# Local attention with keys and values kept in SBUF, tokens i and 34+i on one tile, and the weighted sum on TensorE

## The edit

Tile i holds tokens i and 34+i, so that the six tokens of a query pair are six neighbouring tiles. Their keys and values stay in a ring of ten slots in SBUF, which ScalarE fills from PSUM; nothing of them goes through memory. Tokens 34 and 35 are also needed as the right neighbours of the lower half, and tokens 32 and 33 as the left neighbours of the upper half: one extra tile (`hh`) supplies the latter, a kept copy (`later`) the former. Six slots that wrap around the ring make two instructions out of one. VectorE only multiplies the values, in the order (token, head, channel); TensorE sums the six with an identity as the moving operand, which also turns the result. The scores of pair j are computed ahead of the values of pair j-1, and these ahead of the additions of pair j-2. The loops are unrolled. One embedding tile per pair is made instead of two.

```diff
+EMB = (0, 17, 16, 1, 18) + tuple(range(2, 16))
+HALO = 2
+SLOTS = 10
+LAST = NT - 1
+
+
+def turn_of(i):
+
+    return i if i < HALO else i + 1
+
+
+def tile_of(a):
+
+    return a if a < HALO else None if a == HALO else a - 1
+
+
+def new_tiles(j, ahead):
+
+    return [i for i in (2 * j + ahead, 2 * j + ahead + 1) if i < LAST]
+
+
+def embeds_before(i):
+
+    if i is None:
+        return 3
+    return 2 if i < 2 else 5 if i == 2 else 4 + i // 2 if i < 32 else 3
+
+
+def pieces(j):
+
+    first = 2 * j % SLOTS
+    n = min(KV6, SLOTS - first)
+    return [(0, n, first)] + ([(n, KV6, 0)] if n < KV6 else [])
+
+
+def norm_of(i):
+
+    return 0 if i == LAST else i + 1
...
-            def load_w(j, s, last=False):
-
-                sp.wait_ge(a_st[0], 32 * (j + 2))
-                sp.wait_ge(a_st[1], 32 * (j + (1 if last else 2)))
-                apart(sp)
-                need(sp, w_done, j - 1)
-                apart(sp)
-                for h in range(2):
-                    sp.dma_start(kvw[s][h * B:(h + 1) * B], qkv_v[:, bass.ds(4 * j + 2 * h, KV6), D:3 * D])\
-                      .then_inc(w_in[s], 16)
...
+            def gather(i):
+
+                j, q = i // 2, i % 2
+                pe.wait_ge(w_av, j + 1)
+                pe.wait_ge(a_xnT, turn_of(min(2 * j + 7, LAST - 1)) + 1)
+                need(pe, l_oT, i - 1)
+                for c in range(KC):
+                    for k in range(KV6):
+                        last = pe.matmul(psT[q][:, c * 128:(c + 1) * 128], wval[:, q, k, c * 128:(c + 1) * 128], ident[:],
+                                         start=(k == 0), stop=(k == KV6 - 1))
+                last.then_inc(l_tr, 1)
...
+            for j in range(WT + 2):
+                if j == 2:
                     pe.wait_ge(s_const, 16 * len(CONSTS))
-                if not (isinstance(j, int) and j < 1):
-
-                    pe.wait_ge(a_h0, min(2 * j + 8, ET) if isinstance(j, int) else (2 * j + 8 if patches else ET))
-                    l_part(j - 1, 1 - s)
-                for n in range(normed):
-                    turn(2 * j + 6 + n, n)
-                for n in range(normed):
-                    project(2 * j + 6 + n, n)
-                for n in range(patches):
-                    embed(2 * j + 8 + n, n)
-            steps(pe, step)
-            l_part(WT - 1, 0)
+                done = [2 * (j - 2), 2 * (j - 2) + 1] if j >= 2 else []
+                for i in done:
+                    gather(i)
+                for i in new_tiles(j, 4):
+                    turn(turn_of(i), j)
+                for i in new_tiles(j, 4):
+                    project(turn_of(i))
+                if j + 7 < len(EMB):
+                    embed(j + 7, j)
+                for i in done:
+                    l_project(i)
...
+            def qkv_out(a):
+                s, i = a % 2, tile_of(a)
+                ps = bank[4 + 2 * s]
+                act.wait_ge(a_mm, a + 1)
+                if i is None:
+                    act.copy(kv[B:2 * B, 0, :], ps[0:B, :])
+                    act.copy(kv[B:2 * B, 1, :], ps[B:2 * B, :]).then_inc(a_qkv, 1)
+                    return
+                need(act, w_qk, i // 2 - 1)
+                act.copy(qs[i // 2 % 2][:, i % 2, :], bank[5 + 2 * s][:, 0:D])
+                if i < 2:
+                    act.copy(later[0:B, i, :], ps[B:2 * B, :])
+                need(act, w_av, (i - 8) // 2 + 1 if i >= SLOTS else 0)
+                act.copy(kv[:, (i + 2) % SLOTS, :], ps[:, :]).then_inc(a_qkv, 1)
...
+            for j in range(WT + 3):
+                if 2 <= j < WT + 2:
+                    l_turned(2 * (j - 2))
+                    l_turned(2 * (j - 2) + 1)
+                for i in new_tiles(j, 4):
+                    a_turned(turn_of(i))
+                if j < WT:
+                    w_exp_tile(j)
+                for i in new_tiles(j, 4):
+                    qkv_out(turn_of(i))
+                if j == 3:
+                    l_norm(LAST, hh)
+                if j >= 3:
+                    l_norms(j - 3)
+                if j == WT - 2:
+                    act.wait_ge(w_av, WT - 3)
+                    for n in range(2):
+                        last = act.copy(kv[0:B, (LAST + n + 2) % SLOTS, :], later[0:B, n, :])
+                    last.then_inc(w_edge, 1)
+                if j + 7 < len(EMB):
+                    h0_out(j + 7)
+                for i in new_tiles(j, 6):
+                    a_norm(turn_of(i))
...
+            def w_scores(j):
                 cw.tile(j)
-
-                dve.wait_ge(w_in[s], ((j - s) // 2 + 1) * 64 if isinstance(j, int) else (j - s) * 32 + 64)
-                kk = kvw[s][:, :, 0:D]
-                pv = prod.rearrange("p (q k n) -> p q k n", q=2, k=KV6)
-                cw(v.tensor_tensor(pv, qw[s].unsqueeze(2).to_broadcast([128, 2, KV6, D]),
-                                   kk.unsqueeze(1).to_broadcast([128, 2, KV6, D]), ALU.mult))
+                if j == 0:
+                    dve.wait_ge(s_ring, 1)
+                if j == WT - 1:
+                    dve.wait_ge(w_edge, 1)
+                dve.wait_ge(a_qkv, turn_of(min(2 * j + 3, LAST - 1)) + 1)
+                for lo, hi, first in pieces(j):
+                    shape = [128, 2, hi - lo, D]
+                    last = v.tensor_tensor(prod[:, :, lo:hi, :], qs[j % 2].unsqueeze(2).to_broadcast(shape),
+                                           kv[:, first:first + hi - lo, 0:D].unsqueeze(1).to_broadcast(shape), ALU.mult)
+                last.then_inc(w_qk, 1)
+                dve.wait_ge(w_qk, j + 1)
                 cw(v.tensor_reduce(sc[:].rearrange("p q h k -> p q k h"),
-                                   prod.rearrange("p (q k h d) -> p q k h d", q=2, k=KV6, h=H), AX.X, ALU.add))
-
...
-                need(dve, l_tr, 2 * j - 2)
+                need(dve, l_tr, 2 * j)
                 for q in range(2):
-                    pq = prod[:, q * KV6 * D:(q + 1) * KV6 * D].rearrange("p (h d k) -> p h d k", h=H, d=HD)
-                    vv = kvw[s][:, :, D:2 * D].rearrange("p k (h d) -> p h d k", h=H)
-                    wv_ = w6[:, q * H:(q + 1) * H, :].unsqueeze(2).to_broadcast([128, H, HD, KV6])
-                    last = v.tensor_tensor(pq, vv, wv_, ALU.mult)
-                cw(last)
-                v.tensor_reduce(ow[s][:].rearrange("p q n -> p (q n)"),
-                                prod.rearrange("p (n k) -> p n k", k=KV6), AX.X, ALU.add).then_inc(w_o, 1)
-                dve.wait_ge(w_o, j + 1)
-                dve.sem_inc(w_done, 1)
-            def step(j, s, normed, patches):
-                def l_adds():
-                    if not (isinstance(j, int) and j < 1):
-                        l_add(2 * j - 2, 0)
-                        l_add(2 * j - 1, 1)
-
-                def stats():
-                    if isinstance(j, int) and j == 6:
-                        dve.wait_ge(a_txt, 32)
-                    for n in range(normed):
-                        i = 2 * j + 6 + n
-                        a_stats(i, n, i < ET if isinstance(j, int) else patches > 0)
-
-                w_tile(j, s, l_adds, stats)
-            steps(dve, step)
-            l_add(2 * WT - 2, 0)
-            l_add(2 * WT - 1, 1)
-
-            cl.tile(NT - 1)
-            l_stats(NT - 1, 0)
+                    for lo, hi, first in pieces(j):
+                        weight = w6[j % 2][:, q * H:(q + 1) * H, lo:hi].rearrange("p h k -> p k h").unsqueeze(3)
+                        last = v.tensor_tensor(wval[:, q, lo:hi, :].rearrange("p k (h d) -> p k h d", h=H),
+                                               kv[:, first:first + hi - lo, D:2 * D]
+                                               .rearrange("p k (h d) -> p k h d", h=H),
+                                               weight.to_broadcast([128, hi - lo, H, HD]), ALU.mult)
+                last.then_inc(w_av, 1)
...
+            for a in range(7):
+                a_stats(a)
+            dve.wait_ge(s_const, 16 * len(CONSTS))
+            for j in range(WT + 2):
+                if j < WT:
+                    w_scores(j)
+                for i in new_tiles(j, 6):
+                    a_stats(turn_of(i))
+                if j < WT:
+                    w_sums(j)
+                if 1 <= j <= WT:
+                    w_values(j - 1)
+                if j == 2:
+                    dve.wait_ge(a_text, 32)
+                    l_stats(LAST)
+                if j >= 2:
+                    l_add(2 * (j - 2))
+                    l_add(2 * (j - 2) + 1)
...
-        return [4 * (i // 2) + i % 2 + 2 * h if i < NT - 1 else i * 2 + h for i in range(tiles) for h in range(2)]
+        return [i + 34 * h if i < LAST else i * 2 + h for i in range(tiles) for h in range(2)]
```

More of the change, by code:

```diff
@@ L254, in program @@
         region_b = [mem, ab[1]]
+        usl = [carve(ab, 128, 2, D) for s in range(2)]
+        hh = carve(ab, 128, D)
         xin = [carve(ab, 128, PC, 128) for s in range(2)]
@@ L261, in program @@
```

(222 more changed lines are left out.)

238 lines of the change are left out of this document (64 added, 174 removed).

## The computation

```python
def _L0_attn_ref(x, w_qkv, w_out, b_out):      # ks = 4, stride = 2, heads = 16
    W = (L - ks) // stride + 1
    idx = jnp.arange(W)[:, None] * stride + jnp.arange(ks)[None, :]
    qkv = x[:, idx] @ w_qkv
    q, k, v = jnp.split(qkv, 3, axis=-1)       # each reshaped to (B, W, ks, heads, hd)
    dots = jnp.einsum('bwqhd,bwkhd->bwhqk', q, k) * scale
    attn = jax.nn.softmax(dots, axis=-1)
    o = jnp.einsum('bwhqk,bwkhd->bwqhd', attn, v).reshape(B, W, ks, C)
    o = o @ w_out + b_out
    return jnp.zeros_like(x).at[:, idx.reshape(-1)].add(o.reshape(B, W * ks, C))

h = _L0_tok_ref(x, W_lin, b_lin, class_token, position_embeddings)   # patches @ W_lin + bias + positions
h = jnp.concatenate([h, txt], axis=1)
h = h + _L0_attn_ref(_layernorm(h, axis=-1), w_qkv, w_out, b_out)
h = h + _L0_ffn_ref(_layernorm(h, axis=-1), ...)    # causal attention, then top 2 of 8 experts
```

## Where the time went without the edit

| | |
|---|---|
| time, median of 3 (lowest to highest) | 1632.44 us (1631.14 to 1633.38) |
| the profiled execution, its span | 1634.56 us, 1632.8 us |
| PE, DVE, ACT, POOL busy over the span | 1380.4, 1251.8, 905.8, 453.9 us |
| first score product on DVE | 60.2 us |
| last sum of weighted values on DVE | 444.05 to 447.40 us |

### One profiled run, no edit

The page is one execution under the profiler, slowest core; times in us unless marked ns, Lnnn a source line. Parts: engine busy times, 40 slices in busy tenths (PEclk is TensorE's granted clock), DMA queues, the critical chain, the costliest instruction groups (busy, mean ns, idle before and its releaser), DMA issues.

```text
span 1632.8 us, 31537 instructions
## 1 busy us (share of the span) xinstructions
PE 1380.4 (85%) x9638; PEld 1208.2 (74%) x9638; DVE 1251.8 (77%) x2563; ACT 905.8 (55%) x2498; POOL 453.9 (28%) x614
## 2 busy tenths in 40 slices
PE   6778776766369999996850999999999999999997
PEld 4455443333259888885740999999999999999997
DVE  0478999999858887884754788888888888888885
ACT  1223233232136666663531778778787787877875
POOL 1125544455410000000575122222222222222222
PEclk9898876666569999997975899999999999999998
DMA  4477865556311111112546577677776777867763
GB/s 157 116 190 193 206 147 117 124 124 134 93 31 37 35 32 34 33 30 67 171 152 235 164 226 234 202 236 214 216 244 200 233 220 204 258 199 226 228 203 90
DMA packets 170880, 255.21 MB, mean 156 GB/s; under 512 B 26350, under 2 KB 122748, under 8 KB 170620
## 3 DMA queue, kind: packets, MB, share of 16 engines
q1 hardware_dynamic: 156300, 234.24, 47.5%
q0 software_dynamic: 14448, 19.35, 6.9%
HBM read 201.40 MB, written 52.14 MB: 155 GB/s over the span
## 4 chain that ended last, share of the span: by engine, by line
PE 55%; DVE 19%; DMA 7%; POOL 6%; issue 6%; SPq 5%; ACT 1%; POOLq 0%; DVEq 0%; ACTq 0%
PE bank L989 28%; PE bank L1017 13%; DVE mem L1547 4%; POOL xs_d L1436 3%; DVE mem L1549 3%; DVE mem L1526 3%; DVE sc L1528 3%; PE bank L677 2%; SPq L541 2%; DMA erow<-in_emb 2%; PE bank L799 2%; DMA a_d<-mem 2%; PE bank L819 1%; PE bank L778 1%; SPq L534 1%
## 5 line engine op out<-in xcount | busy, mean ns | idle before, releaser
L989 PE MATMUL bank<-xmh,w12h 128*128 128x256 f32 (+1 forms) x1344 | 379.2, 282 | 1.4 <-DVE xml L1887 1.4
L989 PE MATMUL bank<-xmh,w12l 128*128 128x256 f32 (+1 forms) x1344 | 379.5, 282 | 0.0
L989 PE MATMUL bank<-xml,w12h 128*128 128x256 f32 (+1 forms) x1344 | 379.4, 282 | 0.0
L989 PEld LDWEIGHTS bank<-xmh,w12h 128*128 128x128 f32 x1344 | 259.1, 193 | 1.8 <-DVE xml L1887 1.8
L989 PEld LDWEIGHTS bank<-xml,w12h 128*128 128x128 f32 x1344 | 259.1, 193 | 0.0
L989 PEld LDWEIGHTS bank<-xmh,w12l 128*128 128x128 f32 x1344 | 259.0, 193 | 0.0
L1461 POOL DMA_INDIRECT out_rows<-mem,idm x77 | 123.9, 1609 | 441.8 <-ACT mem L1316 393.5
L1283 ACT ACTIVATE mem<-bank,mem 128x256 f32<-128x256 f32 (+1 forms) x336 | 153.2, 456 | 158.8 <-issue 105.6
L1887 DVE TENSOR_TENSOR w12l<-w,w12h 128x512 fp32r<-128x512 f32 x336 | 218.3, 693 | 29.4 <-ACT w12h L1303 29.4
L1911 DVE SCALAR_TENSOR_TENSOR mem<-bank,mem 128x256 f32<-128x256 f32 (+1 forms) x336 | 154.2, 459 | 109.6 <-ACT mem L1283 109.6
L1303 ACT CAST w12h<-w 128x512 fp32r<-128x512 f32 x336 | 191.8, 624 | 35.2 <-DMA w<-in_w 35.2
(11 more groups left out here) (206 smaller groups left out, 2830.9 us busy)
## 6 DMA issues: line engine op xcount, KB each, us to landing
w<-in_w SPq DMA_DIRECT2D x84, 1024.0 KB, 6.9
w3s<-in_w SPq DMA_DIRECT2D x42, 1024.0 KB, 6.3
mem<-qkv_d SPq DMA_DIRECT2D x34, 768.0 KB, 8.9
qkv_d<-mem SPq DMA_DIRECT2D x70, 192.0 KB, 2.7
mem<-xs_d SPq DMA_DIRECT2D x35, 258.0 KB, 3.1
mem<-in_xp SPq DMA_DIRECT2D x19, 384.0 KB
mem<-in_b SPq DMA_DIRECT2D x42, 128.0 KB, 5.9
us_d<-mem SPq DMA_DIRECT2D x35, 128.0 KB, 2.4
```

The lines of the kernel that those rows point to most:

```text
L989: last = pe.matmul(ps, w[c], x[c], start=(q == 0), stop=(q == len(parts) - 1))
```

## Timing with the edit

Faster: a run takes 4.1% less time than it did.

The changed kernel takes 1564.88 us (median of 4, 1563.43 to 1571.99) against 1632.79 us for the kernel before on the same chip: ratio 0.9589, 95% interval 0.956 to 0.9618, so 68 us faster.

What follows compares the result with a forecast made beforehand. VectorE was taken to pace the first 460 us, TensorE most pairs after the change. 60 us saved over 17 pairs, 5 more at the start, less 4 for a longer tail, gave 1572 us, range 1545 to 1608.

Steps and rivals of the forecast that it cites:

- VectorE paces the stage before: First 460 us: VectorE sets the pace, 22.25 us a pair, busy 46 of every 50 us, while TensorE has gaps.
- The sum and the strided multiply take 5.6 us a pair off VectorE: VectorE, each pair: 3.35 us sum leaves, two 2.81 us multiplies become 1.7 us each; VectorE would allow some 16.7 us.
- TensorE becomes the bound at 19 to 20 us a pair while embeddings last, VectorE afterwards: TensorE needs 19 to 20 us in the first twelve pairs, 16 to 17 in the last five; bound in most.
- The new matmuls were put at 5.5 to 7 us: TensorE, each pair: 48 added matmul instructions of 128 columns for the sum take about 5.5 to 7 us.
- the output projection was put at 2.8 us: TensorE, each pair: the output projection takes 2.8 us of the engine's needed time.
- the embedding at 3.2: TensorE, each pair while embeddings last: one embedding takes 3.2 us.
- The clock would be about 0.87: TensorE before the full attention: nearly always busy, it keeps a granted clock like 0.87, not 0.64.
- 60 us from 17 pairs at 18.7 us: Pairs in the first 460 us: 18.7 us each instead of 22.25, 17 x 3.5 = 60 us saved.
- The trip through memory is worth some 5 us, at the start: Start of the kernel: keys, queries and values no longer pass through memory, saving some 5 us, mostly there.
- Scores ahead cost 4 us of tail: End of the pairs: scores run ahead and two pairs drain at the end, lengthening the tail by 4 us.

## Review

### Why the prediction was right in sum, and where its terms missed

The main cause of the measured 68 us is twofold, in halves of about the same size. The changed kernel with all of VectorE's old work put back, and the sum taken off TensorE with it, took 1598.5 us. So 34 of the 68 us come from the sum over six that left VectorE (3.35 us a pair) and the value multiply that got contiguous (from 2.8 to 1.7 us). The other 36 us are there even so, from keys and values that stay in SBUF and from the order and staging of the pairs. When a store and a load through memory were added to that kernel again, it took 18.5 us more, 16.3 of them by the fourth pair; when it was given the old order of the pairs instead, it took 19 us more, of which up to 12 belong to one pair that waits on the extra tile (`hh`). The two were not put back together.

The two halves lie in different places. All in us, from the profiled executions; a pair is counted from score reduction to score reduction, and the tail runs from the last of these to the full attention:

| | first score reduction | first 4 pairs | next 8 | last 4 | tail |
|---|---|---|---|---|---|
| kernel before | 63.6 | 101.7 | 179.0 | 86.1 | 35.3 |
| changed, with VectorE's old work | 59.9 | 80.5 | 163.6 | 81.5 | 43.3 |
| changed kernel | 58.1 | 70.1 | 162.5 | 62.2 | 42.1 |

Taking work off VectorE pays in the last four pairs and the first four. In the eight between, TensorE is the bound and it brings 1 us. The split holds for VectorE's work as the last thing taken away; what it would bring by itself in the kernel before was not tried.

- *VectorE paces the stage before.* Right. It was busy 46 of 50 us at 22.1 us a pair after the fourth. Some 2 us a pair were idle, though, and only 0.7 us a pair in the changed kernel with all of VectorE's old work.
- *The sum and the strided multiply take 5.6 us a pair off VectorE.* Right as work: two multiplies now take 3.43 us in place of 5.6, and the last four pairs, where VectorE is the bound, take 15.5 us, against 20.4 us with the old work. As time it pays only where VectorE is the bound, and in eight of the pairs it brought 1 us in all. On why the old multiply was slow: putting only the six innermost again, with a distance of 2 KB between them on the reading side, brought 2.81 us back, and the kernel took 23.6 us more. That the run of six is short is not the cost by itself: the sum over six took 3.35 us with the six as neighbours and 5.38 us with 1 KB between them. The Trainium skill, "SBUF — State Buffer", Door 1: The DMA port swizzle, says that accesses within one 16-byte line run at full bandwidth and each access that crosses to a new line pays a penalty. The traces agree in direction: 2.81 against 1.7 us and 5.38 against 3.35 us. No run here varied the distance to find the line's size.
- *TensorE becomes the bound at 19 to 20 us a pair while embeddings last, VectorE afterwards.* Right in which engine, a little low in size: 20.5 us on average from pair 3 to 11, with VectorE waiting about 5 us a pair for the output projection, then 15.5 us. The new matmuls were put at 5.5 to 7 us and took 5.62; the output projection was put at 2.8 us and took 3.4, the embedding at 3.2 and took 3.4.
- *The clock would be about 0.87.* It came out at 0.97 between 148 and 251 us, with TensorE busy for 94.6 of 103 us. In the kernel before it was 0.82 in the same window, with TensorE busy for 80.6 us, and 0.64 from 300 to 400 us, with TensorE busy for 34 to 35 of 50 us. The Trainium skill, "TensorE: Matmul & The Clock Gate", What's actually happening, puts it so that the throttled state is the default and activity releases it. That agrees with the 0.64 before and the 0.97 after. Busy time alone doesn't tell the clock, though: with half of the sum left out TensorE was busy for 94.5 of 103 us again, the clock fell to 0.83 and the pair stayed at 20.4 us on average. So removing those matmuls gave nothing there; why the clock fell is open.
- *60 us from 17 pairs at 18.7 us.* The pair came out at 18.4 us on average, and from the first score reduction to the last it is 366.7 us before and 294.7 after, 72 us less. But the prediction took 22.25 us for every pair before. The true mean was 22.9, because the first four took 25.4 us each. And the 60 us were put down to VectorE's work alone, which was worth 34.
- *The trip through memory is worth some 5 us, at the start.* This is the step that failed, as a size. The place was right. But the trace before has 14.8 us of waits for the loads, 7.8 ahead of the first scores and 7.0 ahead of the second pair's, and a similar trip added to the kernel without it cost 18.5 us. That trip was somewhat slower than the old one, with 20.8 us of such waits, so the old one is put at 12.5 to 18.5 us, an estimate. The 5 us match the earlier start of the scores (5.5 us measured, 3.7 of them without any work off VectorE); the wait of the second pair was left out.
- *Scores ahead cost 4 us of tail.* The tail grew by 7 us. That the new order also hides waits of VectorE was given no term. With the old order on the kernel with all the old VectorE work the time rose by 19 us, 7 of them outside that one pair.

So it was partly luck that the total of 1572 us came close to 1564.9 us: the trip, undersized, and the order, given no gain, stand against the share of the VectorE work, given all of the 60 us and worth 34. Not settled: about 0.9 us a pair in the later pairs (22.1 us before against 21.2 with VectorE's old work and the old order in the changed kernel, about 11 us in all) that neither the trip nor the order explains. The unrolled loops, the one embedding a pair and the new tiles were not tried by themselves.

### What to carry to other kernels

Price a change at the first and last rounds of a loop as well as at its steady pace: here a trip through memory that no later pair waited for held 14.8 us of waits in the first two, and a similar one cost 18.5 us when it was added. Ask in which rounds the engine that gets lighter is the bound: the same work off VectorE brought 19 us in the last four pairs and 1 us in the eight before them. When a sum moves from VectorE to TensorE, see that the layout it leaves behind is also the contiguous one: with the strided order of the multiply alone put back, the kernel took 23.6 us more. And once TensorE is the bound, read its granted clock before counting on fewer matmuls: the time may go into a lower clock.

### What the runs showed of the hardware that was not expected

- Fewer matmuls, same time: TensorE busy 94.60 of 103 us with 474 matmuls at clock 0.97, and 94.53 of 103 us with 357 matmuls at clock 0.83. With 357, each pair had its own stretch at half clock, in which four projection matmuls took 2.08 us in place of 1.13; with 474, it came once in the 103 us. No gap of TensorE in these pairs was over 0.9 us.
- A VectorE reduction over six elements 1 KB apart takes 5.38 us for 3072 elements, and 3.35 us over six neighbours. A multiply over 1536 elements takes 2.81 us with the six innermost, whether its output is side by side or 1 KB apart, and 1.7 us with contiguous reads.
